# Expert weights prepared one expert per pair of images, three row buffers, and a split read of the expert table, in a mixture-of-experts kernel on one core

**Profile.** The page is one execution under the profiler, slowest core; times in us unless marked ns, Lnnn a source line. Parts: engine busy times, 40 slices in busy tenths (PEclk is TensorE's granted clock), DMA queues, the critical chain, the costliest instruction groups (busy, mean ns, idle before and its releaser), DMA issues.

```text
span 1510.2 us, 40983 instructions
## 1 busy us (share of the span) xinstructions
PE 1234.4 (82%) x13752; PEld 1079.6 (71%) x13753; DVE 1118.9 (74%) x2709; ACT 735.9 (49%) x1440; POOL 669.4 (44%) x584
## 2 busy tenths in 40 slices
PE   2677776777776509999999999999999999999555
PEld 1235454554554509999999999999999999999544
DVE  4608888988889457888888888888877777777443
ACT  1355655746656305455555545555554444444233
POOL 0043566566565763444544444444444444444200
PEclk9655766756767559999999999999999999999866
DMA  6103343343332112221333333321111111111499
GB/s 182 56 21 109 101 130 115 105 138 101 111 137 78 61 47 54 75 62 44 103 101 116 101 116 103 116 64 45 47 43 42 38 34 41 40 40 27 159 375 357
DMA packets 99139, 144.78 MB, mean 96 GB/s; under 512 B 17690, under 2 KB 66098, under 8 KB 99064
## 3 DMA queue, kind: packets, MB, share of 16 engines
q1 hardware_dynamic: 68856, 88.78, 19.5%
q0 software_dynamic: 17280, 34.13, 6.7%
q10 hardware_dynamic: 12928, 20.97, 3.8%
HBM read 74.21 MB, written 71.43 MB: 96 GB/s over the span
## 4 chain that ended last, share of the span: by engine, by line
PE 69%; DVE 17%; DMA 5%; issue 4%; ACT 2%; POOL 2%; SPq 1%; POOLq 0%; ACTq 0%; DVEq 0%
PE banks L613 8%; PE banks L612 8%; PE banks L611 8%; DVE residual L815 8%; PE banks L604 8%; PE banks L603 8%; PE banks L605 8%; PE banks L497 5%; DMA arena<-expert_out 4%; DVE residual L887 3%; DVE residual L818 3%; PE banks L565 2%; PE banks L490 2%; PE banks L461 2%; POOL sorted_rows L1234 1%
## 5 line engine op out<-in xcount | busy, mean ns | idle before, releaser
L1243 POOL DMA_INDIRECT expert_out<-arena x284 | 384.2, 1353 | 471.4 <-DVE arena L818 423.3
L611 PE MATMUL banks<-weights,arena 128*128 x2272 | 399.9, 219 | 0.0
L613 PE MATMUL banks<-weights,arena 128*128 x2272 | 399.9, 219 | 0.0
L612 PE MATMUL banks<-weights,arena 128*128 x2272 | 399.9, 219 | 0.0
L815 DVE TENSOR_TENSOR arena<-arena 128x1024 f16<-128x1024 f32 x284 | 348.0, 1225 | 9.8
L768 ACT ACTIVATE arena<-banks 128x1024 f32<-128x1024 f32 x284 | 290.8, 1024 | 127.6 <-PE banks L605 127.1
L1234 POOL DMA_INDIRECT sorted_rows<-residual x256 | 260.7, 1018 | 173.0 <-issue 103.9
L603 PE MATMUL banks<-arena,weights 128*128 128x256 f16 (+1 forms) x1504 | 335.9, 247 | 0.0
L604 PE MATMUL banks<-arena,weights 128*128 128x256 f16 (+1 forms) x1504 | 335.9, 247 | 0.0
L605 PE MATMUL banks<-arena,weights 128*128 128x256 f16 (+1 forms) x1504 | 335.8, 247 | 0.0
L1166 DVE CAST arena<-arena 128x1024 f16<-128x1024 f32 x284 | 201.8, 710 | 136.1 <-ACT arena L768 136.1
(11 more groups left out here) (122 smaller groups left out, 1613.6 us busy)
## 6 DMA issues: line engine op xcount, KB each, us to landing
arena<-sorted_rows SPq DMA_DIRECT2D x284, 66.0 KB
residual<-in_x SPq DMA_DIRECT2D x32, 512.0 KB, 4.0
residual_copy<-residual SPq DMA_DIRECT2D x32, 512.0 KB
residual<-residual_copy SPq DMA_DIRECT2D x32, 512.0 KB
arena<-expert_out SPq DMA_DIRECT2D x32, 512.0 KB, 7.4
out<-arena ACTq DMA_DIRECT2D x32, 512.0 KB, 6.4
expert_out<-arena POOLq DMA_INDIRECT x284
residual<-in_L_ffn_W ACTq DMA_DIRECT2D x8, 512.0 KB, 10.3
```

Source lines behind the costliest of these rows:

```text
L611: pe.matmul(o, a, hi, start=False, stop=False, skip_group_check=True)
L612: pe.matmul(o, b, hi, start=False, stop=False, skip_group_check=True)
L613: return pe.matmul(o, a, lo, start=False, stop=c == FC - 1, skip_group_check=True)
L1243: pool.indirect_dma_start(tokens_dram[:, :], bass.IndirectOffsetOnAxis(ap=row_in[s][:, n, TOKEN:TOKEN + 1].bitcast(U32), axis=0), expert_o ...
```

**Old kernel.**

| what | value |
|---|---|
| time, median of 3 (range) | 1506.13 us (1502.89 to 1512.79) |
| profiled execution: its own time / span of the trace | 1512.18 us / 1510.2 us |
| TensorE (PE) busy | 1234.4 us, 82% |
| VectorE (DVE) busy | 1118.9 us, 74% |
| ScalarE (ACT) busy | 735.9 us, 49% |
| GpSimd (POOL) busy | 669.4 us, 44% |
| 160 to 240 us, stage one: PE, DVE, ACT, POOL busy | 57.28, 69.45, 48.06, 50.56 of 80 us |
| 640 to 1000 us, stage two, paired: PE, DVE busy | 360.00, 294.89 of 360 us |
| 1000 to 1380 us, stage two, to the unpaired rounds: PE, DVE busy | 365.65, 293.39 of 380 us |

**Task.**

```python
x = x + _L0_conv_ref(_ln_c(x), L0_conv_w1, L0_conv_b1, L0_conv_w2, L0_conv_b2)  # gate per pixel: x * sigmoid(w2 . relu(w1 * mean + b1) + b2)
t = _to_tokens(x)                                  # 32 images of 1024 tokens of 128 values
# in _L0_ffn_ref, on _ln_t(t):
logits = xt @ Wr + br                              # 8 experts
top_p, top_idx = jax.lax.top_k(jax.nn.softmax(logits, axis=-1), 2)
weights = top_p / top_p.sum(axis=-1, keepdims=True)
xe = xn[None, :, :] * ln_g[:, None, :] + ln_b[:, None, :]
h = jax.nn.gelu(jnp.einsum('end,edh->enh', xe, W1) + b1[:, None, :], approximate=False)
y = jnp.einsum('enh,ehd->end', h, W2) + b2[:, None, :]
out = (weights[:, :, None] * sel).sum(axis=1)      # sel: the two chosen experts' y of each token
# back outside: t = t + out, and x = _from_tokens(t)
```

**Patch.** The preparation after iteration 0 is gone. In iterations 1 to 8, after TensorE has issued the routing of the previous duo, it folds one expert; ScalarE, after it has copied that duo's normalized tokens and before it normalizes the next duo, writes W1 twice out of PSUM (float32 and float16) and W2 twice (float16 and float32); GpSimd subtracts for that expert ahead of the scatter of its duo. There are three row buffers with their semaphores. In stage two the load of the table entry and the four shifts are issued between the two experts of layer 1, and the four masks stay after layer 1. Left out below: the same replacement of `q` by the buffer's number in further places, and the wait on the new number of preparation steps in VectorE's and SyncE's programs.

```diff
 DUO = 2
+ROW_BUFS = 3
+K_WEIGHTS = 4
 DUOS = IMAGES // DUO
...
+        def expert_part(block, e, low):
+
+            by_expert = weights[:, block * BLOCK_BYTES:(block + FC) * BLOCK_BYTES].bitcast(F16)
+            return by_expert.rearrange("p (c e t h) -> p c e t h", c=FC, e=E, t=2)[:, :, e, low, :]
+
         residual = sb("residual", [P, IMAGES * HW])
...
         gate = [scratch(HW) for _ in range(DUO)]
-        rows = [scratch(DB * ROW).rearrange("p (k c) -> p k c", k=DB) for _ in range(2)]
+        rows = [scratch(DB * ROW).rearrange("p (k c) -> p k c", k=DB) for _ in range(ROW_BUFS)]
         xn_ch = [scratch(512) for _ in range(2)]
...
         margin, share, pos_f = (scratch(DB) for _ in range(3))
-        pos = [scratch(DB).bitcast(U32) for _ in range(2)]
+        pos = [scratch(DB).bitcast(U32) for _ in range(ROW_BUFS)]
         token = scratch(DB).bitcast(I32)
...
-            def fold_weights():
-
-                pe.wait_ge(w_in, 2 * FC * 16)
-                pe.wait_ge(prep_dve, 8)
-                pe.wait_ge(gate_ready, 2 * DUO * 2)
-                for e in range(E):
-                    wait(pe, prep_act, e - 1)
-                    o = z[:, e % 2, :].rearrange("p (c h) -> p c h", c=FC)
-                    pe.matmul(o, fold_w[:, e * P:(e + 1) * P], w1f[:, :, e, :], start=True, stop=False)
-                    pe.matmul(z[:, e % 2, :], bias_row[:, e * P:(e + 1) * P], stage_b1, start=False, stop=True).then_inc(prep_pe, 1)
+            def fold_weights(e):
+                if e == 0:
+                    pe.wait_ge(w_in, 2 * FC * 16)
+                    pe.wait_ge(prep_dve, 8)
+                o = z[:, 1, :].rearrange("p (c h) -> p c h", c=FC)
+                pe.matmul(o, fold_w[:, e * P:(e + 1) * P], w1f[:, :, e, :], start=True, stop=False)
+                pe.matmul(z[:, 1, :], bias_row[:, e * P:(e + 1) * P], stage_b1, start=False, stop=True).then_inc(prep_pe, 1)
             def turn_xn(h, a, half):
                 n = (DUO * h + a) * 2 + half
                 pe.wait_ge(xn_ready, n + 1)
                 wait(pe, xn_copied, n)
                 for b in range(4):
-                    mm = pe.transpose(turned[:, b * P:(b + 1) * P], rows[h % 2][:, NB * a + 4 * half + b, 0:C], ident)
+                    mm = pe.transpose(turned[:, b * P:(b + 1) * P], rows[h % ROW_BUFS][:, NB * a + 4 * half + b, 0:C], ident)
                 mm.then_inc(xn_turned, 1)
...
                 for half in range(2):
+                    if half == 1 and a == 0 and 0 <= h - 2 < E:
+                        pe.wait_ge(prep_act, K_WEIGHTS * (h - 2) + 2)
                     pe.matmul(z[:, half, :], gate_h[:, a * P:(a + 1) * P], gate_w[:, half * 512:(half + 1) * 512],
...
                 if has(h - 1):
-                    if h == 1:
-                        pe.wait_ge(prep_act, E)
                     turn_xn(h - 1, 0, 0)
...
                         route_tokens(h - 1, 1, half)
+                if 0 <= h - 1 < E:
+                    fold_weights(h - 1)
                 if has(h + 1):
                     turn_hidden(h + 1)
                     for a in range(DUO):
                         gate_logits(h + 1, a)
-                if h == 0:
-                    fold_weights()
             pe.wait_ge(table_in, 16)
-            pe.wait_ge(prep_pool, 2)
+            pe.wait_ge(prep_pool, 2 * E)
             pe.wait_ge(rank_steps, DUOS * K_RANK)
...
-            def read_experts(i, s):
+            def load_experts(i, s):
                 packed = pe.value_load(table[0:1, bass.ds(i * ENTRY + (s // UNROLL * ENTRY + s % UNROLL), 1)])
                 for n in range(HALVES):
                     for m in range(2):
                         pe.reg_alu(chosen[s % 3][n][m], packed, EXPERT_DIGIT[n][m], ALU.arith_shift_left)
+
+            def mask_experts(s):
                 for n in range(HALVES):
...
                     mm.then_inc(h_ready, 1)
+                    if m == 0 and load_next:
+                        load_experts(i, s + 1)
...
                         turn_tile(i, s + 1)
-                    layer1(i, s, paired)
+                    layer1(i, s, paired, not (last and s == slots - 1))
                     if not (last and s == slots - 1):
-                        read_experts(i, s + 1)
+                        mask_experts(s + 1)
                     if not (first and s == 0):
                         layer2(i, s - 1, paired if s else paired_last)
                 if last:
                     layer2(i, slots - 1, paired)
             turn_tile(0, 0)
-            read_experts(0, 0)
+            load_experts(0, 0)
+            mask_experts(0)
             round_of_tiles(0, True, True, first=True)
...
-            def scale_weights():
-
-                for e in range(E):
-                    act.wait_ge(prep_pe, e + 2)
-                    nc.scalar.activation(w1f[:, :, e, :], z[:, e % 2, :].rearrange("p (c h) -> p c h", c=FC), ACT.Copy)
-                    nc.scalar.activation(w2f[:, :, e, :], w2f[:, :, e, :], ACT.Copy, scale=WSCALE).then_inc(prep_act, 1)
-
-            def high_weights():
-                act.wait_ge(prep_act, E)
-                for c in range(FC):
-                    nc.scalar.activation(part_of(w1[c], 0), w1f[:, c], ACT.Copy)
-                    nc.scalar.activation(part_of(w2[c], 0), w2f[:, c], ACT.Copy).then_inc(prep_act, 1)
+            def high_weights(e):
+                act.wait_ge(prep_pe, e + 2)
+                folded = z[:, 1, :].rearrange("p (c h) -> p c h", c=FC)
+                nc.scalar.activation(w1f[:, :, e, :], folded, ACT.Copy).then_inc(prep_act, 1)
+                nc.scalar.activation(expert_part(0, e, 0), folded, ACT.Copy).then_inc(prep_act, 1)
+                nc.scalar.activation(expert_part(FC, e, 0), w2f[:, :, e, :], ACT.Copy, scale=WSCALE).then_inc(prep_act, 1)
+                nc.scalar.activation(w2f[:, :, e, :], w2f[:, :, e, :], ACT.Copy, scale=WSCALE).then_inc(prep_act, 1)
...
                     act.wait_ge(norm_steps, (h + 1) * K_NORM)
-                    wait(act, scattered[p % 2][0], p // 2 * 16 * NB)
+                    wait(act, scattered[p % ROW_BUFS][0], p // ROW_BUFS * 16 * NB)
                     norm_x1(p, 0, 0)
                     norm_x1(p, 0, 1)
                     copy_xn(p, 0, 0)
-                    wait(act, scattered[p % 2][1], p // 2 * 16 * NB)
+                    wait(act, scattered[p % ROW_BUFS][1], p // ROW_BUFS * 16 * NB)
                     norm_x1(p, 1, 0)
                     copy_xn(p, 0, 1)
                     norm_x1(p, 1, 1)
                     copy_xn(p, 1, 0)
                     copy_xn(p, 1, 1)
+                if 0 <= h - 1 < E:
+                    high_weights(h - 1)
                 if has(h + 1):
...
                     tanh(p, 1)
-                if h == 0:
-                    scale_weights()
-                    high_weights()
...
-            for c in range(FC):
-                pool.wait_ge(prep_act, E + c + 1)
-                lo1 = nc.gpsimd.tensor_sub(part_of(w1[c], 1), w1f[:, c], part_of(w1[c], 0))
-                lo2 = nc.gpsimd.tensor_sub(part_of(w2[c], 1), w2f[:, c], part_of(w2[c], 0))
-            lo1.then_inc(prep_pool, 1)
-            lo2.then_inc(prep_pool, 1)
+            def low_weights(e):
+                pool.wait_ge(prep_act, K_WEIGHTS * (e + 1))
+                for block, whole in ((0, w1f), (FC, w2f)):
+                    nc.gpsimd.tensor_sub(expert_part(block, e, 1), whole[:, :, e, :], expert_part(block, e, 0)).then_inc(prep_pool, 1)
             for h in range(DUOS):
-                q = h % 2
-                if h >= 2:
+                if h < E:
+                    low_weights(h)
+                r = h % ROW_BUFS
+                if h >= ROW_BUFS:
                     for a in range(DUO):
-                        pool.wait_ge(scattered[q][a], h // 2 * 16 * NB)
+                        pool.wait_ge(scattered[r][a], h // ROW_BUFS * 16 * NB)
                         pool.sem_inc(pool_gate, 1)
-                nc.gpsimd.tensor_copy(rows[q][:, :, TOKEN:TOKEN + 1].bitcast(I32), token.unsqueeze(2)).then_inc(token_steps, 1)
+                nc.gpsimd.tensor_copy(rows[r][:, :, TOKEN:TOKEN + 1].bitcast(I32), token.unsqueeze(2)).then_inc(token_steps, 1)
                 pool.wait_ge(token_steps, h * 2 + 1)
...
                 for m in range(DB):
-                    pool.indirect_dma_start(rows_dram[:, :], bass.IndirectOffsetOnAxis(ap=pos[q][:, m:m + 1], axis=0),
-                                            rows[q][:, m, :], None, bounds_check=ROWS - 1,
-                                            oob_is_err=False).then_inc(scattered[q][m // NB], 16)
+                    pool.indirect_dma_start(rows_dram[:, :], bass.IndirectOffsetOnAxis(ap=pos[r][:, m:m + 1], axis=0),
+                                            rows[r][:, m, :], None, bounds_check=ROWS - 1,
+                                            oob_is_err=False).then_inc(scattered[r][m // NB], 16)
```

(24 more changed lines are left out.)

**After the run.** Run time went down by 0.73%.

| kernel | median us (range, runs) | ratio to the kernel before, 95% interval |
|---|---|---|
| before | 1508.57 (1501.63 to 1514.58, 10) | |
| changed | 1498.41 (1492.37 to 1502.78, 10) | 0.9927, 0.9906 to 0.9947 |

The change makes the kernel 0.7% faster, 10 us. The profiled execution of the changed kernel took 1492.53 us, span 1490.4 us: it is one of the fastest of its ten, while the profiled one of before (1512.18 us) lies near the slow end of that kernel's range. The two spans differ by 20 us, the medians by 10. So what follows is read stretch by stretch, not from the spans.

The account below looks back on a forecast made before the run. The prediction took stage one as bounded by a ring of waits through TensorE, VectorE and ScalarE, and stage two by TensorE. Its terms summed as 1506 - 38 + 24 - 9 = 1483 us, with 1466 to 1502 us holding it 8 times in 10.

Parts of the forecast that it names:

- the case within 1%: Whole kernel: the changed time lies within 1% of the kernel before; chance 0.25.
- Taking the weights' preparation in one block out gives 38 us: Stage one: ScalarE's gap from 63.6 us to its second norm at 102.98 us goes, giving back 38 to 39 us.
- Each fold iteration grows by 3 us, 24 us in all: Stage one, eight iterations: ScalarE's norm starts 5 us later, 2 us absorbed, so each grows about 3 us, 24 us together.
- ScalarE's norm was forecast 5 us later: Fold iterations: ScalarE waits for the fold to 232.6 us, then makes four writes to 234.7 us, so its norm starts later.
- 2 us of it were to be absorbed: Fold iterations: 2 us of the norm's 5 us delay is absorbed because VectorE is choosing experts meanwhile.
- The split read gives 9 us: Stage two: it gives back most of TensorE's 14.8 us of waits for its own sequencer ahead of layer 2, say 9 us.
- a new wait between the experts of layer 1: Stage two, in the slower case: the read in the middle of layer 1 stalls TensorE as much as the old one did.
- The third buffer gives about 1 us at most: Stage one's scatters: the third row buffer gives about 1 us at most, as the last scatter waited only 1.15 us for VectorE.
- The way to slower: Nothing absorbed, 5 us plus 1 us in each of eight iterations (48 us), read stalls as before: 1516 us; slower by over 1%: 0.05.
- the ring of waits through TensorE, VectorE and ScalarE: Stage one: waits passing through these three engines bound it, and the preparation in one piece stops them.

**Why the prediction was right in its direction and wrong in its size.**

Forecast were 1483 us and 0.70 for a gain of over 1%. Measured were 1498.4 us against 1508.6 us, 0.7% less, which is the case within 1% that was given a chance of 0.25. The time is inside the forecast range of 1466 to 1502 us; the gain is less than half of the 23 us forecast. That the direction is right is in part luck: stage one was to give 14 us (38 us at the front less 24 us in the iterations) and gave none, and the smaller term, the split read, carried the whole gain.

**The main cause of the outcome.** All of the gain comes from the read of the expert table in two pieces, which takes 14.6 to 14.8 us of waits off TensorE in the unpaired rounds. With that read alone put into the kernel before, the time fell to 1492.84 us, a ratio of 0.9915 (0.9882 to 0.9948). The preparation in eight pieces with its third row buffer gives nothing, and is rather a small loss: with the read in one piece again, the changed kernel took 1513.75 us, a ratio of 1.0057 (1.0029 to 1.0084) to the kernel before. It gives back 35 to 39 us at the front and takes 42 to 44 us in eight iterations.

**Taking the weights' preparation in one block out gives 38 us: right.** With the new preparation and the read in one piece, TensorE's transposes behind the block's place start at 70.2 us instead of 105.7 to 109.2 us, 35 to 39 us less, by two executions of the old preparation. In the changed kernel's own execution they start at 67.8 us, 38 to 41 us less.

**Each fold iteration grows by 3 us, 24 us in all: this is the step that failed.** It grew by 5.3 us on average, 42 us in all, with the read in one piece, and by 39 us in all in the changed kernel's own execution, whose first iteration grew by 1.2 us and the other seven by 5.4 to 5.7 us. The growth of these seven has two parts.
- ScalarE's norm was forecast 5 us later, and it was 4.9 us later. That mechanism was right. But 2 us of it were to be absorbed, and only 1.2 us were: VectorE waited 3.66 us for the gate. With ScalarE doing its W2 writes and its norm ahead of the wait for the fold, the same work took 1482.2 us, 16 us less by the medians and 11 us by the ratios, and the wait was 1.09 us. So this cost was in the order on ScalarE and not in the length of the fold.
- GpSimd's subtractions were no term at all. The prediction priced only what TensorE and ScalarE take on. GpSimd has time to spare, 8.8 us of waiting for VectorE in one iteration, but its subtractions hold VectorE. VectorE's multiply took 2.59 us beside them and 0.70 us when they were cut to 2 of 128 columns, which brought the kernel to 1489.7 us, 9 us less. The Trainium skill says in "SBUF — State Buffer", section "SBUF: two separate sides", that a VectorE operation with two SBUF inputs and a GpSimd operation that reads SBUF exclude each other for a whole instruction. The traces agree for this multiply, which has two SBUF inputs and took 2.59 us against 0.70 us. The kernel before shows a hold too: four small VectorE operations took 1.94 us together, beside the last subtraction of its single block, which ran until 114.26 us, and 0.69 us in later iterations:

```profile
112.14 2.12 POOL L1215 TENSOR_TENSOR weights<-residual,weights 128x1024 f16<-128x1024 f32 x1
112.91 1.94 DVE L815 TENSOR_TENSOR residual<-residual 128x32 f32<-128x32 f32 x4
...
222.77 0.69 DVE L815 TENSOR_TENSOR residual<-residual 128x32 f32<-128x32 f32 x4
```

**The split read gives 9 us: the term was mis-sized.** It was 14.6 to 14.8 us in the traces. The read alone gave 13 us by its ratio, and undoing it in the changed kernel cost 15.3 us by the medians. The prediction took off 6 us without a row for them. It named a new wait between the experts of layer 1 as a danger, and there is next to none: with the read alone in the kernel before, TensorE stood idle 1.8 us there from 580 to 1390 us.

**The third buffer gives about 1 us at most: nearly right.** With two buffers the changed kernel took 1499.54 us, 1.1 us more, and in the traces the last pair of images is scattered 1.7 us later, counted from the last fold iteration.

**The way to slower** had each fold iteration growing by 6 us and the read giving nothing. The first half nearly happened, 5.3 us; the second did not.

The sum with measured terms depends on the execution of the old preparation that is taken. With the one of the kernel before it is 39.0 us less at the front, 42.1 us more in the fold iterations, 14.6 us less in stage two and 1.7 us less by the buffer: 13.2 us less. With the other it is 35.4 us less, 43.6 us more, 14.6 us less and 1.7 us less: 8.1 us less. Measured were 10.2 us.

**What to carry to other kernels.**

When work is moved off a block of its own into a pipeline, price it on every engine that it can hold, not only on those it runs on: here an engine with spare time stopped the one that had none. On an engine with a fixed order, put what doesn't depend on the awaited result in front of the wait; that alone was worth 16 us by the medians. And where a trace shows an engine waiting for its own sequencer, try to issue the register work in another place, between two rows of matmuls: this was the whole gain here.

**What the runs showed of the hardware that was not expected.**

- VectorE was held over two GpSimd instructions in a row, not one. In the changed kernel GpSimd's two subtractions took 2.27 us together, and VectorE's multiply did not get in between them (214.74 us to 217.33 us).
- The hold goes the other way too. GpSimd's copy of 16 elements per partition took 0.69 to 0.71 us in the seven iterations of the changed kernel in which it started while VectorE's long multiply was under way (as at 216.70 us), and 0.21 to 0.29 us in the others.
- With ScalarE's W2 writes and its norm ahead of its wait for the fold, the multiply of the gate's second half began by its record at 208.09 us, 0.58 us ahead of GpSimd's subtraction, and still ended after it: 3.43 us. The section of the Trainium skill named above lets whichever starts first have the ports for its whole instruction. The recorded starts of this run differ from that, and the measurement decides; whether the claim on the ports comes later than the recorded start was not tried.
- TensorE's granted clock shows in the ring of waits through TensorE, VectorE and ScalarE that bounds stage one. In the kernel with ScalarE's order changed and the subtractions cut, the same four matmuls of the gate took 1.98 us in a stretch with a mean grant of 0.89 and 3.78 us in one with a grant of 0.50, 1.2 GHz, and the iteration that holds them was 2.1 us longer. The Trainium skill, "TensorE: Matmul & The Clock Gate", section "What's actually happening", has just these two rates, half and full; the ratio here was 3.78 / 1.98 = 1.9.
